# Identity transpositions on TensorE ahead of the first rows of each phase

**Profiler page.** The page is one execution under the profiler, slowest core; times in us unless marked ns, Lnnn a source line. Parts: engine busy times, 40 slices in busy tenths (PEclk is TensorE's granted clock), DMA queues, the critical chain, the costliest instruction groups (busy, mean ns, idle before and its releaser), DMA issues. The chain is left out here.

```text
span 1410.1 us, 27864 instructions
## 1 busy us (share of the span) xinstructions
PE 1208.4 (86%) x7802; PEld 746.9 (53%) x7802; DVE 1052.5 (75%) x4314; ACT 764.0 (54%) x1698; POOL 698.0 (50%) x1115
## 2 busy tenths in 40 slices
PE   5674897379999999999999999999999964774994
PEld 4563675225555555555555555555555534663773
DVE  5776797258887887887887887888887716874895
ACT  4674565115555555555565565565565525782663
POOL 2666577233543543543543544544544313664775
PEclk9887899579999999999999999999999997997998
DMA  9423564075556556556556556556645317224562
GB/s 309 135 85 126 165 197 148 31 184 154 139 135 164 150 137 162 154 136 159 156 136 177 139 136 157 159 136 154 163 121 154 81 46 250 85 81 148 171 199 95
DMA packets 150663, 204.92 MB, mean 145 GB/s; under 512 B 19737, under 2 KB 125616, under 8 KB 150384
## 3 DMA queue, kind: packets, MB, share of 16 engines
q1 hardware_dynamic: 119312, 116.31, 27.0%
q0 software_dynamic: 28320, 84.18, 23.8%
q10 hardware_dynamic: 2880, 2.66, 0.7%
HBM read 82.70 MB, written 71.86 MB: 110 GB/s over the span
## 5 line engine op out<-in xcount | busy, mean ns | idle before, releaser
L1209 ACT ACTIVATE at_probs<-bank 128x512 f32<-128x512 f32 (+1 forms) x768 | 389.6, 526 | 349.8 <-PE bank L1326 349.2
L1041 DVE CUSTOM_DVE_ANT_0 at_masked<-bank,at_causal 128x128 bf16<-128x128 f32 (+3 forms) x1024 | 460.8, 482 | 101.0 <-PE bank L1310 97.4
L929 POOL TENSOR_SCALAR_AFFINE_SELECT at_probs<-at_probs 128x256 f32<-128x256 f32 x512 | 202.5, 420 | 435.7 <-ACT at_probs L1209 434.2
L1324 PE MATMUL bank<-at_qs,at_ks_hi 97*128 97x512 f16 (+3 forms) x1024 | 309.4, 302 | 6.0 <-ACT at_probs L1209 2.5
L1326 PE MATMUL bank<-at_qs,at_ks_lo 96*128 96x512 f16 (+3 forms) x1024 | 281.2, 300 | 0.0
L1310 PE MATMUL bank<-at_ks_hi,at_qs 96*128 96x128 f16 (+3 forms) x1024 | 265.2, 301 | 6.3 <-DVE at_nmax L1041 5.2
L604 PE MATMUL bank<-ffn_we,f_sxT 128*128 x568 | 156.9, 400 | 10.3 <-issue 7.1
L1324 PEld LDWEIGHTS bank<-at_qs,at_ks_hi 97*128 97x128 f16 x1024 | 99.0, 97 | 114.9 <-issue 48.8
L1340 PE MATMUL bank<-at_probs,at_v 128*32 128x512 f32 (+3 forms) x2048 | 152.6, 439 | 2.4 <-POOL at_probs L929 1.4
L1326 PEld LDWEIGHTS bank<-at_qs,at_ks_lo 96*128 96x128 f16 x1024 | 100.7, 98 | 93.8 <-issue 47.6
L251 POOL DMA_INDIRECT routed<-f_rows,f_row_i x128 | 123.9, 968 | 51.6 <-issue 32.4
(11 more groups left out here) (128 smaller groups left out, 1907.4 us busy)
## 6 DMA issues: line engine op xcount, KB each, us to landing
f_srow<-routed SPq DMA_DIRECT2D x130, 130.0 KB, 2.4
at_qs<-at_rot_q POOLq DMA_DIRECT2D x64, 256.0 KB, 3.2
at_ks_hi<-at_rot_k_hi POOLq DMA_DIRECT2D x64, 256.0 KB, 4.5
at_ks_lo<-at_rot_k_lo POOLq DMA_DIRECT2D x64, 256.0 KB, 5.3
f_rows<-in_x SPq DMA_DIRECT2D x16, 512.0 KB, 9.4
at_x<-x SPq DMA_DIRECT2D x16, 512.0 KB, 4.8
scratch_k_hi<-at_k_hi SPq DMA_DIRECT2D x32, 256.0 KB, 3.3
scratch_k_lo<-at_k_lo SPq DMA_DIRECT2D x32, 256.0 KB, 3.3
```

Source lines behind the costliest of these rows:

```text
L929: nc.gpsimd.affine_select(out=tiles, in_=tiles, compare_op=ALU.is_ge, fill=0.0, base=0, pattern=[[0, 2], [1, P]], channel_multiplier=-1).t ...
L1041: last = nc.vector.tensor_tensor_reduce(masked[:, (p - (p > 2)) % 2, at:at + n], bank[:, at:at + n], causal[:, T - n:T], 1.0, MASKED, ALU. ...
L1209: nc.scalar.activation(probs[:, g % 2, hq, at:at + n], SC[(s + j) % 2][:, 0:n], ACT.Exp, scale=SCALE).then_inc(probs_ready, 1)
L1324: nc.tensor.matmul(bank[:, at:at + n], ks_hi[:, slot, keys], qs[:, slot, kt * P:T], start=True, stop=False)
```

**Old kernel.**

| what | us |
|---|---|
| median of three runs | 1418.41 (1414.36 to 1423.06) |
| profiled execution, its time and its span | 1412.12 and 1410.1 |
| TensorE busy, share of the span | 1208.4, 86% |
| VectorE, ScalarE, GpSimd busy | 1052.5, 764.0, 698.0 |
| mean granted TensorE clock over the span | 0.945 of full speed |
| granted clock, 160 to 240 us | 1.00 |
| granted clock, 240 to 260, 260 to 280, 280 to 300, 300 to 320 us | 0.62, 0.67, 0.77, 0.75 |
| granted clock, 1140 to 1160, 1160 to 1180 us | 0.83, 0.66 |
| first instruction of GpSimd in f1 and in f2 | at 2.22 and at 1163.27 |
| TensorE's first transpositions of rows in f1, attention, f2 | at 14.61, 266.44, 1172.89 |
| TensorE's idle time just before them | 14.61, 6.05, 13.77 |
| the first sixteen gate products in f2 | 3.62, from 1176.99 |

**Computes.**

```python
def ffn(x, Wg, bg, We, be):
    probs = softmax(x @ Wg + bg)
    idx = argmax(probs)                  # one of 256
    p = probs[idx]
    e = idx % 8
    return relu(x @ We[e] + be[e]) * p

def attn(x, W_kv_down, W_k_up, W_v_up, W_q, W_q_rope, W_k_rope, W_o):
    c_kv = x @ W_kv_down
    k_rope = rotary(c_kv @ W_k_rope); q_rope = rotary(x @ W_q_rope)
    k, v, q = c_kv @ W_k_up, c_kv @ W_v_up, x @ W_q      # 16 heads of 16
    scores = (q @ k.T + q_rope @ k_rope.T) / sqrt(48), causal
    return (softmax(scores) @ v) @ W_o

x = x + 0.5 * ffn(layernorm(x))
x = x + attn(layernorm(x))
x = x + 0.5 * ffn(layernorm(x))
```

**Change tried.** Three loops of transpositions of the 128x128 identity are added to TensorE's program: 84 at the start of f1 and 62 at the start of f2, into the bank of the first gate product, and 32 in attention behind the set-up products, into the first of the three banks of the row maxima. Nothing reads what they write. They wait for no semaphore and release none.

```diff
                     last.then_inc(rank_ready, 1)
 
+
+                for _ in range(84 if weights else 62):
+                    nc.tensor.transpose(gate_ps[0][:, 0:P], ident[:], ident[:])
                 transposes(0)
                 pe.wait_ge(w_loaded, 16)
                 pe.wait_ge(made, 3)
...
                     last = nc.tensor.matmul(SC[1][:, 2 * R * c:2 * R * (c + 1)], w_downT[:, c, :], w_kr[:], start=True, stop=True)
                 last.then_inc(set_up, 1)
+
+                for _ in range(32):
+                    nc.tensor.transpose(MX[0][:, 0:P], ident[:], ident[:])
                 for u in range(N_U):
                     if u == U_QKR:
                         pe.wait_ge(set_up, 6)
```

**Estimate beforehand.** The change could act only at phase heads, where TensorE waits for the first normalised rows, then works at its lower clock. Gains 2.4 + 2.5 + 0.7 = 5.6 us from 1418.4 gave 1412.8, predicted as 1413 us, between 1407 and 1420.

**After the run.** The edit hardly moved the run time (-0.41%).

The changed kernel takes 1412.74 us (median of 20, 1407.05 to 1415.90) against 1417.91 us before (median of 20, 1413.92 to 1424.50): ratio 0.9959, 95% interval 0.9945 to 0.9972, 5.2 us between the medians. So two whole spans set side by side hide the gain, and the heads of the phases have to be compared piece by piece.

The account below looks back on a forecast made before the run.

Parts of the forecast that it names:

- three terms: Gains forecast at the heads of the phases: 2.4 us in the first, 2.5 us in attention, 0.7 us in the third.
- The loops would end just ahead of the rows, and cost little: Phase heads: 84 transpositions end near 14 us, 32 about 266 us, 62 near 1172 us, costing little or nothing.
- the forecast's slow case of 1429 us: All three loops: clock stays low, transpositions take 0.22 us; 84 end 6 us late, 32 one, 62 four; about 1429 us.
- Attention, 2.5 us forecast: Attention's head: transpositions give 0.9 us, first projection drops from 3.48 to 1.88 us; the first two batches' chain follows.
- The first phase, 2.4 us forecast: First phase's head: TensorE saves up to 2.6 us before the gate's first half; VectorE waited only 2.36 us, so 2.4 counted.
- The third phase, 0.7 us forecast: Third phase's head: TensorE was already warm before the gate and VectorE waited only 0.74 us, so 0.7 us gain.

**Why the total was right and two of its three terms were not.**

The main cause is the level of TensorE's clock through the projection of batch 0 at the head of attention. With the 32 transpositions the first eight row transpositions there took 1.09 us instead of 1.97 and the first projection 1.95 us instead of 3.48. With only these 32 the kernel took 0.9970 of the time before (0.9952 to 0.9988). With the two feed-forward loops and without those 32 it took 1.0017 (1.0004 to 1.0029), and with loops cut to 40, 8 and 30, which end several microseconds ahead of the rows, 1.0003 (0.9982 to 1.0024).

| loops: first phase, attention, third phase | time over before (interval) | head of attention, us |
|---|---|---|
| none (two traces) | 1 | 47.43, 48.48 |
| 84, 32, 62 (two traces) | 0.9959 (0.9945 to 0.9972) | 45.85, 46.24 |
| 0, 32, 0 | 0.9970 (0.9952 to 0.9988) | 44.83 |
| 84, 32, 0 | 0.9938 (0.9914 to 0.9961) | 44.47 |
| 84, 32, 62 and the gap behind the first rows filled | 0.9947 (0.9925 to 0.9969) | 44.10 |
| 84, 0, 62 | 1.0017 (1.0004 to 1.0029) | 49.86 |
| 0, 0, 62 | 1.0008 (0.9986 to 1.0030) | 49.19 |
| 40, 8, 30 | 1.0003 (0.9982 to 1.0024) | 48.48 |

The head is counted from VectorE's first instruction of attention to its first row maximum. All five traces with the 32 lie below all five without them, 45.1 against 48.7 us in the mean, and all versions with the 32 are faster than before while none without them is.

**The loops would end just ahead of the rows, and cost little.** They did in the first trace: 84 ended at 14.4 us with 0.37 us left, 32 ended 0.33 us ahead of the rows. In five traces the 84 took 10.8 to 12.1 us, where the forecast had 12, against 18.5 us had all been at 0.22 us. That the clock rises under transpositions was the doubt behind the forecast's slow case of 1429 us, and it does: 21 from 4 to 8 us, 39 from 8 to 12 us, then eight row transpositions in 1.09 us. The Trainium skill, "TensorE: Matmul & The Clock Gate", Part 4: PE-mode transpose, states of one kernel that full rate does not engage for transpose mode, since it does not count as work in the same way. For the f32 transpositions of this kernel the traces differ, and the measurement decides.

**Attention, 2.5 us forecast.** The mechanism was right and the size a little small. In the first pair of traces the row transpositions and the first projection gave 2.35 us (3.71 against 6.06 us from the first row transposition to the second projection). The last projection of batch 0, behind the next wait, starts 17.01 us instead of 20.31 us after the first row transposition, 3.3 us in all. Batch 1 gave back 1.5 us of it in this trace: from its first transposition to its last projection it took 13.3 instead of 11.8 us, at the lower level for longer. With the 32 alone that stretch took 11.9 us and nothing was given back. TensorE's wait for the rows of batch 1 was 3.56 us in both traces, and the level differed all the same. With the 32 alone, and in the changed kernel:

```profile
284.88 1.06 PE L1266 MATMUL bank<-ident,at_xn 128*128 128x128 f32 x8 [3.56 <-DVE at_xn L990]
```
```profile
287.37 1.57 PE L1268 MATMUL bank<-ident,at_xn 128*128 128x128 f32 x8 [3.56 <-DVE at_xn L992]
```

The longer stretch of 13.0 to 13.3 us stands in four of the five traces with the 32 and in two of the five without them. Over all traces the head is 3.6 us shorter.

**The first phase, 2.4 us forecast.** This step failed. The forecast took the whole wait of VectorE for the gate, 2.36 us, as gain, and took for granted that TensorE, once warm, stays so to the gate. It overlooked an order that stands in the code: ScalarE normalises the first and the second group before it copies the first transposed group out, so TensorE, done early with the first group, stands idle for 2 us and gains nothing by having been early. ScalarE's rows, before and changed, show the copy starting at the same time:

```profile
15.44 2.07 ACT L295 ACTIVATE f_xn<-f_rows,f_shift 128x256 f32<-128x256 f32 x4 [0.88 <-DVE f_shift L372]
17.42 1.05 ACT L304 ACTIVATE f_xT<-bank 128x512 f32<-128x512 f32 x2
```
```profile
15.41 2.07 ACT L295 ACTIVATE f_xn<-f_rows,f_shift 128x256 f32<-128x256 f32 x4 [0.73 <-DVE f_shift L372]
17.39 1.05 ACT L304 ACTIVATE f_xT<-bank 128x512 f32<-128x512 f32 x2
```

Behind that gap the second group is quicker only where the clock held. In the first trace of the changed kernel it had fallen behind 2.29 us: the second group took 1.93 us and VectorE began the gate 0.8 us earlier than before. In another trace of the same kernel the clock held through 1.94 us and VectorE waited for nothing. Of the four traces with the 84 and the gap left open, this is the only one where it held throughout (in the other three the eight took 1.48 to 1.94 us). With 20 more transpositions in the gap the second group took 1.04 us, the gate products 3.62 us, and VectorE again did not wait, so it is the gap that decides. From the first row transposition to VectorE's gate it took 8.7 us in the mean of four traces without the 84 and 7.5 us in four with them and the gap left open: 1.2 us instead of 2.4. Counted from the start of the execution nothing of it is left: VectorE began the gate at 22.2 us with the 84 and at 22.3 us without them, since the first row transposition stood at 14.7 us with them and at 13.6 us without, and VectorE's first instruction of attention came at 256.4 and 255.5 us. The rows came anywhere from 13.1 to 15.7 us, and whether the loop delays them is not shown.

**The third phase, 0.7 us forecast.** This step failed as well, as no gain was found. From the first instruction of the phase to VectorE's gate it took 16.4 us in the mean of four traces without the 62 and 16.8 us in four with them. The single traces scatter from 15.8 to 17.2 us and from 15.1 to 18.3 us. Without this loop the other two gave 0.9938 (0.9914 to 0.9961), no worse than all three, and the loop alone gave 1.0008 (0.9986 to 1.0030). The first trace of before, from which the 0.7 us was read, was a lucky one: the gate products took 3.62 us in it and 4.88 us in another trace of the same kernel. The loop brings the first row transpositions to the upper level (1.04 us), but then comes the same gap, 2.79 us in the first trace of the changed kernel, and the second group took 1.94 us. In five of six traces with a loop here the loads of rows were also issued 0.7 to 2.1 us more slowly. In the trace of the loop alone they were not, all groups ran at the upper level and VectorE began the gate after 15.1 us, the earliest of all, and still the kernel was no faster. With 12 more transpositions in the gap the second group took 1.07 us and the gate products 3.62 us.

So the gain of 5.6 us was forecast and 5.2 us measured, and 1412.8 us came out at 1412.7, partly by luck, because errors cancelled: the attention term was 1.1 us too small, and the two feed-forward terms, 3.1 us together, were by the heads too large by 2 us or more. The sum of the parts is still short. 3.6 us at the head of attention is less than the 5.2 us measured, and adding the middle values of the 32 alone and of the feed-forward loops gives 0.9987, not 0.9959. The intervals nearly allow it. The whole times also put the 84 higher than the heads do when the 32 stand beside them: without the last loop 0.9938, with the 32 alone 0.9970 (0.9952 to 0.9988), 4.5 us apart, though from different chips and with intervals that overlap. Which remainder is real stays open. One thing that goes the other way is visible: in all four traces with both the 84 and the 32, the last output products of attention ran at the lower level (3.58 to 3.75 us for eight) and in the other six at the upper (1.97 us). From the first row maximum to the third phase these four took 860.3 us in the mean (859.0 to 862.7) and the other six 858.4 us (857.2 to 860.7). What shifts the clock there was not found.

The Trainium skill, "TensorE: Matmul & The Clock Gate", Part 1: The HAM clock gate (the "warmup" mystery), says that the number of slow matmuls at a start varies from run to run of one kernel. The traces agree: 12.10 and 10.79 us for the same 84 instructions.

**What to carry to other kernels.**

In this kernel filler work on TensorE paid where the engine itself then leads a chain with no long wait close behind, as the projections at the head of attention. It did not where the next engine in the chain imposes its own order, so that the time won by the first warm group is idled away and the clock may fall meanwhile. Before adding such a loop, read what comes after the first warm group: in the first phase here the wait for the second one decided. Try each loop alone and each one left out. Here no gain was found for the one ahead of the third phase, and a head that scatters by 1 to 2 us needs several traces of both kernels before a term of 1 us is believed.

**What the runs showed of the hardware that had not been expected.**

- Transpositions of the identity raise TensorE's clock: 21 were done from 4 to 8 us, then 39 from 8 to 12 us. The granted clock of the profile read 1.00 in both of these stretches, so over a few microseconds it is the durations that tell the level.
- The length of a gap alone does not tell whether the level holds. Behind 1.94 us of idle time it held in one trace (1.06 us for eight transpositions). It had fallen behind 2.29 us in another (1.93 us) and behind 1.49 us in a third (1.94 us), while behind 4.46 us it fell only under the eight (1.25 us). Behind the same 3.56 us ahead of batch 1 of attention the eight took 1.06 to 1.07 us in four traces and 1.57 to 1.94 us in six.
- A loop on TensorE, which moves no data of its own, came with slower issue of SyncE's loads: eight in 7.77 to 9.14 us in five of six traces, against 7.01 to 7.07 us in four traces without it. The cause is open.
